# Graph layer: another order of the slots ahead of the first gather, and gaps of blocks in one subtraction

**Profiler page.** How to read it: one execution, slowest core, us unless ns; L and a number is a source line. 1 busy time by engine, 2 the same in 40 slices (tenths; PEclk the granted TensorE clock), 3 DMA queues, 4 the chain that set the end, 5 groups by cost and what they waited for, 6 DMA issues and landing times.

```text
span 1547.7 us, 27755 instructions
## 1 busy us (share of the span) xinstructions
PE 1396.0 (90%) x8258; PEld 810.4 (52%) x8258; DVE 915.5 (59%) x1957; ACT 859.9 (56%) x1726; POOL 1140.3 (74%) x1181
## 2 busy tenths in 40 slices
PE   6667599999999999999999999999999999999996
PEld 5545155555555555555555555555555555555553
DVE  8987755655555555565656555555556565655552
ACT  4458556555555555556555555555655655555640
POOL 5772477777777777777777777777777777777775
PEclk9878799999999999999999999999999999999998
DMA  8117633333333333333333333333333333333332
GB/s 213 47 58 198 172 89 88 94 94 94 94 93 87 97 89 91 88 92 92 88 93 93 91 91 93 88 94 90 91 86 94 92 87 91 93 93 92 93 86 73
DMA packets 119510, 149.42 MB, mean 97 GB/s; under 512 B 21964, under 2 KB 101516, under 8 KB 119166
## 3 DMA queue, kind: packets, MB, share of 16 engines
q0 software_dynamic: 50256, 104.06, 26.6%
q1 hardware_dynamic: 69104, 43.57, 10.4%
HBM read 124.99 MB, written 22.56 MB: 95 GB/s over the span
## 4 chain that ended last, share of the span: by engine, by line
PE 50%; POOL 17%; DVE 12%; issue 10%; DMA 7%; ACT 3%; ACTq 0%; POOLq 0%; DVEq 0%; SPq 0%
PE bank L1428 26%; POOL XE L682 16%; PE bank L1419 12%; PE bank L1408 7%; DMA XE<-table,srci 6%; PE bank L1439 4%; DVE XE L1183 2%; DVE HB L932 2%; DVE XE L1178 1%; DVE XE L1177 1%; DVE XE L1163 1%; ACT XE L843 1%; DVE XE L1179 1%; DVE HB L921 1%; DVE XE L977 1%
## 5 line engine op out<-in xcount | busy, mean ns | idle before, releaser
L682 POOL DMA_INDIRECT XE<-table,srci x1047 | 1047.8, 1001 | 359.4 <-issue 292.5
L843 ACT CAST XE<-bank 128x462 f32 (+1 forms) x1548 | 769.1, 579 | 572.3 <-PE bank L1419 571.6
L1428 PE MATMUL bank<-HB,XE 128*128 128x387 bf16 x4214 | 862.4, 327 | 1.0 <-ACT XE L843 1.0
L1428 PEld LDWEIGHTS bank<-HB,XE 128*128 128x128 bf16 x4214 | 409.6, 97 | 286.0 <-ACT XE L843 1.3
L1163 DVE TENSOR_SCALAR XE<-XE,rel 128x1372 bf16<-128x1372 f16 x516 | 304.6, 597 | 268.0 <-PE bank L1419 265.7
L1419 PE MATMUL bank<-XE 128*128 128x462 bf16 (+1 forms) x1548 | 397.3, 358 | 23.7 <-DVE XE L1163 20.3
L1408 PE MATMUL bank<-XE 128*128 128x387 bf16 x1047 | 342.6, 327 | 62.5 <-DMA XE<-table,srci 24.5
L1419 PEld LDWEIGHTS bank<-XE 128*128 128x128 bf16 x1548 | 144.2, 97 | 170.0 <-DVE XE L1163 36.9
L1177 DVE COPY XE<-bank 128x129 f32<-128x129 f32 x131 | 37.9, 289 | 291.1 <-PE bank L1408 280.7
L1408 PEld LDWEIGHTS bank<-XE 128*128 128x128 bf16 x1047 | 101.3, 97 | 183.1 <-issue 68.2
L1148 DVE TENSOR_TENSOR XE<-bank,rel 128x1536 bf16<-128x1536 f32 x88 | 152.7, 1735 | 0.0
(11 more groups left out here) (155 smaller groups left out, 460.1 us busy)
## 6 DMA issues: line engine op xcount, KB each, us to landing
XE<-table,srci POOLq DMA_INDIRECT x1047, 2.7
XE<-in_x SPq DMA_DIRECT2D x97, 64.0 KB
XE<-own_rows SPq DMA_DIRECT2D x97, 64.0 KB
out_nodes<-XE SPq DMA_DIRECT2D x97, 64.0 KB, 1.9
table<-HB SPq DMA_DIRECT2D x4, 1358.0 KB, 12.1
XE<-in_x SPq DMA_DIRECT2D x6, 896.0 KB, 10.8
own_rows<-XE SPq DMA_DIRECT2D x5, 896.0 KB, 3.8
table<-HB SPq DMA_DIRECT2D x6, 388.0 KB, 8.4
```

The lines of the kernel that those rows point to most:

```text
L682: pool.indirect_dma_start(G[:, n % SLOTS, :], None, table3[:, :], bass.IndirectOffsetOnAxis(ap=srci[:, c0 + j:c0 + j + 1], axis=0)).then_i ...
L843: A_.copy(A[s % 2][:, h0:h1, bass.ds(column, W14)], BUILD[i][:, 0:(h1 - h0) * W14].rearrange("p (h w) -> p h w", w=W14)).then_inc(counts_m ...
L1428: last = T.matmul(DENSE[s % 2][:, 0:3 * (D + 1)], A[s % 2][:, h, :], H3[:, h, 0:3 * (D + 1)], start=(h == 0), stop=(h == HI - 1), skip_gro ...
```

**Timings so far.**

| what | value |
|---|---|
| median of 3 runs (lowest, highest) | 1552.96 us (1548.91, 1556.37) |
| the profiled execution, and its span | 1549.64 us, 1547.7 us |
| PE busy | 1396.0 us, 90% |
| VectorE (DVE) busy | 915.5 us, 59% |
| ScalarE (ACT) busy | 859.9 us, 56% |
| GpSimd (POOL) busy | 1140.3 us, 74% |
| first indirect gather | at 169.51 us |

**Task.**

```python
N, E, D = 12500, 200000, 128          # dst is sorted
h = relu(layernorm(x))                # x: (N, D)
degs = segment_sum(ones(E), dst, N)
norm = maximum(degs, 1.0) ** -0.5
msg = concat([h[dst], h[src]], -1) @ W.T + b
msg = (norm[src] * norm[dst])[:, None] * msg
out = x + segment_sum(msg, dst, N)
```

**Modification.** The tables of slots are replaced. Statistics of passes 1, 2 and 3 come together in slot 1. The check of the relative places moves from slot 7 to slot 1, the check of the blocks from slot 14 to slot 6, and its sum from slot 20 to slot 9. The splits follow a list instead of a formula. Counts, degrees and norms of the later groups move to other slots, and the parts of the norms are written in five pieces instead of four. On GpSimd the same work is put into functions and called in another order. The gaps of blocks, a chain of linked subtractions of one column each, become one wide subtraction of a shifted copy, with one column copied.

```diff
-    SPLIT_FROM = 6
-    SPLITS_TO = [min(max(0, u - 1), max(0, (u - SPLIT_FROM) * 13 // 10)) for u in range(NU + 1)]
-    SPLITS = [list(range(SPLITS_TO[u], SPLITS_TO[u + 1])) for u in range(NU)]
-    SPLITS.append(list(range(SPLITS_TO[NU], NU + 2)))
-
-    CUT_AT = {2: 0, 8: 1, 11: 2, 14: 3}
-    HOT_AT = {3: 1, 9: 2, 12: 3}
-    COUNT_END = {1: 0, 7: 1, 10: 2, 13: 3}
-    TURN_END = {3: 0, 9: 1, 12: 2, 15: 3}
-    DEG_AT = {4: 0, 10: 1, 13: 2, 16: 3}
-    NORM_AT = {5: 0, 11: 1, 14: 2, 17: 3}
-    STATS_AT = {0: 1, 1: 2, 4: 3, 6: 4, 7: 5, 8: 6}
-    BASE_AT, CHECK_REL_AT, CHECK_AT, SUM_AT, FLAG_END = 0, 7, 14, 20, 22
+    SPLIT_AT = [8, 9, 9, 9, 10, 11, 12, 12, 14, 16, 16, 17, 18, 18, 18, 19, 19, 20, 20, 21, 22, 24, 25, 26, 26, 27, 28, 28, 28, 28]
+    SPLITS = [[e for e in range(NU + 2) if SPLIT_AT[e] == u] for u in range(NU + 1)]
+
+    COUNT_END = {1: 0, 6: 1, 10: 2, 17: 3}
+    CUT_AT = {3: 0, 9: 1, 13: 2, 18: 3}
+    HOT_AT = {5: 1, 9: 2, 16: 3}
+    TURN_END = {3: 0, 9: 1, 14: 2, 18: 3}
+    DEG_AT = {5: 0, 9: 1, 15: 2, 19: 3}
+    NORM_AT = {8: 0, 10: 1, 19: 2, 24: 3}
+    STATS_AT = {1: (1, 2, 3), 3: (4,), 7: (5,), 8: (6,)}
+    PARTS_AT = {8: (0, 2), 11: (2, 3), 19: (3, 4), 20: (4, 6), 25: (6, 7)}
+    BASE_AT, CHECK_REL_AT, CHECK_AT, SUM_AT, FLAG_END = 0, 1, 6, 9, 21
...
-            for i in range(2):
-                means(i)
-                centred_rows(i)
-            variances(0)
+            def block_gaps():
+
+                link(U.tensor_tensor(ahead[:, :, 0:GP], bases, offs[:, :, 0:GP], ALU.subtract))
+                U.tensor_copy(gaps[:, :, 0:1], ahead[:, :, 0:1])
+                U.memset(gaps[:, :, GP:GP + 1], FAR)
+                U.tensor_tensor(gaps[:, :, 1:GP], ahead[:, :, 1:GP], ahead[:, :, 0:GP - 1], ALU.subtract)
...
             pool.wait_ge(dst_ready, 1)
             U.tensor_tensor(rel, dstT[:, :], rel, ALU.subtract).then_inc(rel_ready, 1)
+            means(0)
+            centred_rows(0)
+            means(1)
+            centred_rows(1)
+            variances(0)
             means(2)
+            list_places()
+            means(3)
+            means(4)
+            block_columns()
             centred_rows(2)
...
-            means(3)
+            variances(1)
+            means(5)
             centred_rows(3)
-            variances(1)
...
-            link(U.tensor_tensor(gaps[:, :, 0:GP], bases, offs[:, :, 0:GP], ALU.subtract))
-            U.memset(gaps[:, :, GP:GP + 1], FAR)
-            for q in range(GP - 1, 0, -1):
-                link(U.tensor_tensor(gaps[:, :, q:q + 1], gaps[:, :, q:q + 1], gaps[:, :, q - 1:q], ALU.subtract))
-            for i in range(4, 6):
-                means(i)
-                centred_rows(i)
+            means(6)
             variances(2)
-            means(6)
+            variances(3)
+            block_gaps()
+            centred_rows(4)
+            centred_rows(5)
+            nodes_of_places()
             centred_rows(6)
-            variances(3)
```

More of the change, by code:

```diff
@@ L232, in gnn_layer @@
         first_i, beyond = rel.bitcast(i32), rel[:, 0:S * GP].rearrange("p (s k) -> p s k", k=GP)
-        passed = rel[:, 0:S * (GP + 1)].rearrange("p (s k) -> p s k", k=GP + 1)
+        passed, ahead = (rel[:, i * S * (GP + 1):(i + 1) * S * (GP + 1)].rearrange("p (s k) -> p s k", k=GP + 1) for i in range(2))
         AW = HI * P // 2
@@ L610, in variances, with list_places @@
                 U.tensor_tensor(var[:, s], var[:, s], dif[:, s], ALU.add).then_inc(var_ready, 1)
-            for i in range(2):
-                means(i)
-                centred_rows(i)
-            variances(0)
+            places = in_steps(rel2)[:, :, NR * GR:K]
+            bases = in_steps(base)[:, :, NR * GR:K]
+            def list_places():
+                pool.wait_ge(base_ready, 1)
+                U.tensor_tensor(rel2[:, 0:CS].rearrange("p (r k) -> p r k", k=GR), dstT[:, 0:CS].rearrange("p (r k) -> p r k", k=GR),
+                                base[:, 0:CS:GR].unsqueeze(2).broadcast_to([P, N1, GR]), ALU.subtract)
+                for i in range(NR):
+                    U.tensor_tensor(in_steps(rel2)[:, :, GR * i:GR * (i + 1)], in_steps(dstT)[:, :, GR * i:GR * (i + 1)],
+                                    in_steps(base)[:, :, GR * i:GR * i + 1].broadcast_to([P, S, GR]), ALU.subtract)
+                for c0, k in TAIL:
+                    U.tensor_tensor(rel2[:, c0:c0 + k], dstT[:, c0:c0 + k], base[:, c0:c0 + 1].broadcast_to([P, k]), ALU.subtract)
+                link(U.tensor_tensor(places, in_steps(dstT)[:, :, NR * GR:K], bases, ALU.subtract))
@@ new lines, in block_columns @@
+            def block_columns():
+                U.memset(offs[:, :, 0:1], 0.0)
+                link(U.tensor_tensor(span, span, bases, ALU.subtract))
+                for q in range(GP):
+                    link(U.tensor_tensor(offs[:, :, q + 1:q + 2], offs[:, :, q:q + 1], span[:, :, q:q + 1], ALU.add))
+                link(U.tensor_tensor(offs, offs, nodes[:, 0:GP + 1].unsqueeze(1).broadcast_to([P, S, GP + 1]), ALU.add))
+                U.tensor_copy(off_i[0:1, :].rearrange("p (s k) -> p s k", k=GP), offs[0:1, :, 0:GP])
+                pool.wait_ge(rel_checked, 1)
+                U.tensor_tensor(beyond, places, span, ALU.subtract).then_inc(places_ready, 1)
@@ new lines, in block_gaps, with nodes_of_places @@
+            def block_gaps():
[3 more added lines that the diff above has]
+                U.tensor_tensor(gaps[:, :, 1:GP], ahead[:, :, 1:GP], ahead[:, :, 0:GP - 1], ALU.subtract)
+            def nodes_of_places():
+                pool.wait_ge(outside_ready, 1)
+                link(U.tensor_scalar(passed, offs, place[:, 0:1], None, ALU.is_le))
+                link(U.tensor_tensor(passed, passed, gaps, ALU.mult))
+                U.tensor_scalar(RB[:, 0:N1], base[:, 0:CS:GR], place[:, 0:1], None, ALU.add)
+                RBs = RB[:, N1:N1 + S * (NR + 1)].rearrange("p (s i) -> p s i", i=NR + 1)
+                U.tensor_scalar(RBs[:, :, 0:NR], in_steps(base)[:, :, 0:NR * GR:GR], place[:, 0:1], None, ALU.add)
+                for i, (c0, k) in enumerate(TAIL):
+                    U.tensor_scalar(RB[:, N1 + S * (NR + 1) + i:N1 + S * (NR + 1) + i + 1], base[:, c0:c0 + 1], place[:, 0:1], None, ALU.add)
+                RBp = RBs[:, :, NR:NR + 1]
+                link(U.tensor_tensor(RBp, passed[:, :, 0:1], passed[:, :, 1:2], ALU.add))
+                for q in range(2, GP + 1):
+                    link(U.tensor_tensor(RBp, RBp, passed[:, :, q:q + 1], ALU.add))
+                U.tensor_scalar(RBp, RBp, place[:, 0:1], None, ALU.add).then_inc(lists_done, 1)
@@ L617, in _ @@
             pool.wait_ge(dst_ready, 1)
             U.tensor_tensor(rel, dstT[:, :], rel, ALU.subtract).then_inc(rel_ready, 1)
+            means(0)
[3 more added lines that the diff above has]
+            variances(0)
             means(2)
+            list_places()
+            means(3)
+            means(4)
+            block_columns()
             centred_rows(2)
-            pool.wait_ge(base_ready, 1)
-            U.tensor_tensor(rel2[:, 0:CS].rearrange("p (r k) -> p r k", k=GR), dstT[:, 0:CS].rearrange("p (r k) -> p r k", k=GR),
-                            base[:, 0:CS:GR].unsqueeze(2).broadcast_to([P, N1, GR]), ALU.subtract)
@@ L626, in _ @@
[L626 to L632, removed]
@@ L633, in _ @@
-            link(U.tensor_tensor(places, in_steps(dstT)[:, :, NR * GR:K], bases, ALU.subtract))
-            means(3)
-            centred_rows(3)
-            variances(1)
[L638 to L642, removed]
@@ L643, in _ @@
-            U.tensor_copy(off_i[0:1, :].rearrange("p (s k) -> p s k", k=GP), offs[0:1, :, 0:GP])
-            pool.wait_ge(rel_checked, 1)
-            U.tensor_tensor(beyond, places, span, ALU.subtract).then_inc(places_ready, 1)
-            link(U.tensor_tensor(gaps[:, :, 0:GP], bases, offs[:, :, 0:GP], ALU.subtract))
-            U.memset(gaps[:, :, GP:GP + 1], FAR)
-            for q in range(GP - 1, 0, -1):
-                link(U.tensor_tensor(gaps[:, :, q:q + 1], gaps[:, :, q:q + 1], gaps[:, :, q - 1:q], ALU.subtract))
@@ L651, in _ @@
-            for i in range(4, 6):
-                means(i)
-                centred_rows(i)
-            variances(2)
-            means(6)
-            centred_rows(6)
-            variances(3)
[L658 to L669, removed]
@@ L670, in _ @@
-            U.tensor_scalar(RBp, RBp, place[:, 0:1], None, ALU.add).then_inc(lists_done, 1)
+            variances(1)
+            means(5)
+            centred_rows(3)
+            means(6)
+            variances(2)
+            variances(3)
[3 more added lines that the diff above has]
+            nodes_of_places()
+            centred_rows(6)
             quick = flag_value(pool)
@@ L957, in norms, with norm_parts @@
                 V.tensor_tensor(scale[:, s], rstd[:, s], norm[:, s], ALU.mult).then_inc(scale_ready, 1)
-            def norm_parts(g):
-                s = slice(*PAIR_TILES[g])
```

(10 more changed lines are left out.)

**Outcome.** The edit saved 0.86% of the run time.

The kernel after takes 1539.6 us (1537.65 to 1541.14, 4 runs) against 1553.12 us before, a ratio of 0.9914 with a 95% interval of 0.9887 to 0.9941: 13.5 us or 0.9% faster, with 9.2 to 17.5 us as the interval. The two profiled executions lie 9.2 us apart (spans of 1547.7 and 1538.5 us).

What follows compares the result with a forecast made beforehand. VectorE was taken to bound the kernel before the first gather. Its idle stretches, 5.5 + 7.9 = 13.4 us, were the ceiling; three quarters, 10 us, gave 1553 - 10 = 1543 us, range 1535 to 1551 us.

Steps and rivals of the forecast that it cites:

- the two terms of the sum: VectorE's idle time before the first gather: 5.5 us of 100 to 120 us and 7.9 us of 140 to 160 us.
- The kernel is bound by VectorE before the first gather: Before the first gather VectorE, not the matrix work, sets the limit: busy 19.83 of 20 us from 80 to 100 us.
- 5.5 us of idle VectorE between 100 and 120 us come back: VectorE's gap from ScalarE's place checks in slot 14 would be filled by moving them to slot 6: at most 5.5 us.
- the wait for the split: ScalarE does the place checks in slot 14 ahead of the split VectorE needs: 5.30 us in one piece.
- 7.9 us of idle VectorE between 140 and 160 us come back: VectorE's gap in the late slots would be filled by splits that lag their unit: at most 7.9 us.
- The exchange of the late slots: Late units are scaled in the slot that transforms them, so VectorE and ScalarE wait for each other, 1.70 us for one unit.
- the wrong ceiling: Most that VectorE's two idle stretches before the first gather could give back: 5.5 + 7.9 = 13.4 us.
- Three quarters of the ceiling come back, 10 us: Of the 13.4 us of VectorE's idle time before the first gather, three quarters were taken as gain, 10 us.
- The 12 us that the gaps cost GpSimd are off the path: GpSimd's cheaper gaps save 12 us that return only as rows reaching VectorE and ScalarE earlier; GpSimd has 40.76 us to spare.
- The splits start one slot later, and lag their unit by two or three slots for most of the way: The new split order before the first gather fills VectorE's gaps, but leaves four splits for the last slot instead of three.
- The gather loop does not change, and the store of the last rows stays ahead of it: The gather loop behind the changed part stays the same, and the last rows are still stored before it; no size given.
- The forecast of a loss: VectorE idle from 45 to 80 us, splits piling up on ScalarE: 12 us lost against 7 won, 1558 us; slower 0.07.

**Why the prediction was right.**

The forecast was 1543 us, within 1535 to 1551, and faster with a chance of 0.60; the kernel takes 1539.6 us. Direction and size are right. Of the two terms of the sum, idle stretches of VectorE that the change would fill, one was real and one was worth nothing.

**The main cause.** The gather can start when the last table store has landed. The last eleven of the 13 table stores stand on SyncE's queue behind the store of the own rows of pass 4, which waits for ScalarE's copy of unit 19. From there the DMA engines have 896 KB of own rows, 3 x 1358 KB and 2813 KB of table to write, 7.97 MB (a KB is 1024 bytes here) in 34.2 us or 233 GB/s, with a DMA share of 1.12 from 130 to 155 us, which is full. The change brings that copy, and so the store, from 134.82 to 122.63 us, 12.2 us, and the gather comes 12.7 us earlier. In nine of the ten kernels profiled here the gather follows that store by 32.3 to 35.4 us, whatever was edited; in the tenth, where one 1358 KB store was moved ahead of it and nothing else was changed, by 29.1 us.

What held that copy back in the kernel before is not VectorE at the end, but a chain through three engines. ScalarE makes the block check of slot 14 from 109.11 to 115.0 us; GpSimd waits for it, and then computes the node places; ScalarE's copies of the later units wait for those, and from there ScalarE works without a pause up to unit 19 (134.21 us). Timelines of GpSimd and of ScalarE before:

```profile
115.13 1.70 POOL L659 TENSOR_SCALAR XE<-XE,place 128x559 f32<-128x559 f32 x1 [9.48 <-ACT HB L794]
...
127.60 1.15 POOL L670 TENSOR_SCALAR RB<-RB,place 128x43 f32<-128x43 f32 x1
```

```profile
128.78 1.07 ACT L740 COPY XE<-bank 128x512 f32<-128x512 f32 x2 [2.74 <-POOL RB L670]
```

In the kernel after the check is done by then, the node places end at 97.0 us and no copy waits for them, and VectorE sets the pace up to the copy. Windows from 20 us to that store, before (third busy time: VectorE):

```profile
20.00:134.82 114.82, 80.31 (x653) 61.90 (x654) 103.68 (x311) 58.96 (x125) 79.62 (x115) 0.79 0.29 85
```

and after:

```profile
20.00:122.63 102.63, 72.97 (x652) 58.54 (x653) 101.39 (x305) 60.05 (x122) 71.52 (x111) 0.83 0.32 96
```

VectorE idles 114.82 - 103.68 = 11.1 us before and 102.63 - 101.39 = 1.2 us after: 9.9 of the 12.2 us, as an account of its time and not as a cause for each microsecond. The other 2.3 us are less busy time up to that point, with six instructions fewer done by then. The runs show the causes in part. With only the block check back in slot 14, the store came 4.7 us later; with only the early statistics and counts back, 3.2 us; with these two and the late splits back, 6.5 us; with all slot tables as before and only GpSimd's order and gaps new, 12.3 us, and the gain was gone (ratio 0.9996 and gather at 170.3 us). The 5.8 us between the last two were not taken apart.

- **The kernel is bound by VectorE before the first gather.** In the kernel after right up to the copy of unit 19, where it is busy 19.6 us or more of each 20 us. In the kernel before only up to some 104 us: then comes the chain above. Behind the own rows both are bound by stores. The Trainium skill, in "DMA: Bandwidth & Descriptors", section "Anatomy of one DMA — SWDGE (gpsimd) path", says that a semaphore wait happens on the issuing sequencer before dispatch, not in the DMA engines. By that rule a table store that is ready stands behind an own-row store that is not; the trace agrees for SyncE's queue here, as one such store put ahead brought the gather 4.9 us earlier, to 151.9 us.
- **5.5 us of idle VectorE between 100 and 120 us come back.** Right as a term and in its reason: the check in slot 14 held ScalarE for 6 us. With only the check back, VectorE waited 7.1 us more for ScalarE up to that store, the store came 4.7 us and the gather 4.2 us later. The prediction had the wait for the split; the longer way, over GpSimd's node places, it left out.
- **7.9 us of idle VectorE between 140 and 160 us come back.** This is the step that failed. The exchange of the late slots, where VectorE and ScalarE wait for each other, was real and went away, but it lay behind the store that decides. Taken out of the kernel before, it gave a ratio of 1.0002 and a gather 2.0 us earlier in the trace; put back into the kernel after, it moved the gather by 0.7 us. The step took an idle engine for the limit and did not look at the DMA share of the same row, 1.13.
- **What stood in its place.** In the account of VectorE's time: a wait of 3.4 us for the counts at 34 us, outside the stretches that the sum used, and the 2.3 us less busy time ahead of that store. By chance the sum 3.4 + 6.2 + 2.3 = 11.9 us is near the 13.4 us of the wrong ceiling. That the 3.4 us were a cause is not shown: with the early statistics and counts back that wait did not return.
- **Three quarters of the ceiling come back, 10 us.** The share was not derived; the waits up to the store went almost wholly (9.6 us to none by the list of waits), and those behind it gave next to nothing. That 10 us is near the 12.7 us of the gather is luck.
- **The 12 us that the gaps cost GpSimd are off the path.** Right: the chain of eleven subtractions back alone left 1538.8 us, though in the trace the gather came 2.9 us later, by node places that were late. The 15.27 us were no property of the chain; in that kernel it took 7.10 us.
- **The splits start one slot later, and lag their unit by two or three slots for most of the way.** Two misreadings of the list: they start in slot 8 instead of 6, and units 0 to 13 are split five to eight slots behind their number. No cost of it can be seen, since statistics and digits kept VectorE busy 19.86 of 20 us between 40 and 60 us.
- **The gather loop does not change, and the store of the last rows stays ahead of it.** The first is right within the spread. The second was said and not used: it held the answer.

The forecast of a loss (VectorE idle from 45 to 80 us while GpSimd works on the lists) did not happen: VectorE was busy 19.86 and 19.60 us of the two stretches from 40 to 80 us.

**What to carry to other kernels.**

Before idle time is summed into a ceiling, find the event that the end hangs on and sum only what lies ahead of it; an engine that idles behind that event can be costing nothing, as here, where 7.9 us of it at a DMA share of 1.13 were worth nothing that the times show. Follow the wait for that event through all engines: here it ran from a check on ScalarE over lists on GpSimd back to ScalarE. On a queue that issues in order, look for a transfer that waits while ready ones stand behind it: moving one of them gave 4.9 us with no compute changed. When a schedule is retuned, undo its groups one by one and read a milestone in the trace (here the first gather), as the 3 to 5 us of a group are hard to tell from the spread of a gather loop of some 1366 us.

**What the runs showed of the hardware.**

VectorE and GpSimd slow each other, and it falls on single operations. (The profile's times on GpSimd are rougher than those of the other engines.) The 28 compares of the first digits (lines 932 and 945) took, in the timeline of VectorE before,

```profile
19.25 6.03 DVE L932 TENSOR_SCALAR HB<-HB 128x448 bf16<-128x448 bf16 x28
```

and after, with GpSimd's 2.96 us subtraction and 3.58 us of centring moved beside them, when the longest of the 28 took 2.92 us:

```profile
20.04 10.72 DVE L945 TENSOR_SCALAR HB<-HB 128x448 bf16<-128x448 bf16 x28
```

The other way round, a GpSimd operation on one column took 10.21 us beside VectorE's compares and splits (0.36 us after), and the eleven small subtractions 15.27 us in one place and 7.10 us in another. The Trainium skill, in "GPSIMD Engine Reference", section "Key points", says that the two share SBUF interfaces and contend when VectorE runs in a two-port mode or reads two SBUF inputs; the traces agree that they contend, but no run here tells which of the two it is. Moving GpSimd's work thus changes VectorE's busy time too: up to the store of the own rows of pass 4 it was 97.4 us with the chain of gaps back against 101.4 us in the kernel after, and 106.1 us with the old tables and the new GpSimd order against 103.7 us in the kernel before.
